# Attention stacks and value tiles written from SBUF to SBUF instead of through a DRAM scratch

## Chip, cores and metric

One core of one Trainium2 chip. The metric is the device time of one execution in microseconds (us), median of three runs. Beside it one execution was taken with the hardware profiler; its trace is what the rows below come from.

## What is computed

One transformer layer with a mixture of experts, in float32, on x of 16 sequences x 256 tokens x 128 channels:

```
qkv = layernorm(x) @ W_attn + b_attn            # 16 heads of 8 channels
q, k = rope(q), rope(k)                         # the angle depends on the head, not on the position
att = softmax(where(causal, q k^T / sqrt(8), -inf))
x = x + (att v) @ W_proj + b_proj
gate = top2_softmax(layernorm(x) @ Wg + bg)     # 6 experts, 2 chosen
x = x + sum_e gate_e * (gelu(layernorm(x) @ W1_e + b1_e) @ W2_e + b2_e)
```

## The kernel before

The 16 sequences are worked in 8 pairs p of two sequences b (512 tokens). The engines' programs are written out by hand, one list for each engine, with semaphores between them. One step of the PE list (`step`, L1133) holds, woven together: the rest of pair p's attention, the front part of pair p+1 (normalise, transpose, q, k and v), and the experts of pair p-1 (`up`, L1107, `lower`, L1120). Each engine works strictly in the order of its list, so a wait holds up all that stands behind it.

**Stacks.** The rotation is folded into the weights once at the start (`rotate`, L904), so q and k come from one matmul each as 128 rows (head, channel) x 512 tokens. Each is cut into three bfloat16 parts whose sum carries float32 accuracy: the first part by ACT (L571), the rest by DVE (L729, L731), the third part by POOL (L443). A score is the sum of six products of parts, and these lie under each other in the contraction: in `q_stack` and `k_stack` each half r of the heads has 64 rows, of which 6 x 8 = 48 hold (term, channel), and 8 heads x 512 tokens in the free direction. To get from 128 rows (head, channel) to rows (term, channel), SP writes the six parts to DRAM (`front`, L364 to L373), waits for all of them, and reads them back in 12 transfers with 8 KB for each row (`stack`, L355, called in `back`, L379). There are two stacks of each kind, for odd and even pairs.

**Maxima.** PE computes the scores once for their row maxima (`maxima`, L976), DVE reduces them (L746), cuts the 128 x 32 maxima into three bfloat16 parts (L757 to L763), PE transposes these (L1012) and ACT copies them to `maxT` (L577). ACT then issues two transfers of 12 KB (`shift`, L581, L586), which put them as three further rows under the 48 of `q_stack`, against rows of ones in `k_stack`. The second computation of the scores (`score`, L1015) so yields them with the maximum taken off. It waits for these transfers at its first unit of each sequence (L1019): `score(p, 5)` for b = 1. ACT takes the exponential (L597), PE multiplies with the values (`value`, L1040), POOL adds up the probabilities (L482).

**Values.** v comes out as 128 tokens x (4 tiles x 128). DVE adds the bias (L737); SP writes it to DRAM (L377) and reads it back four times (L390) as `v_four`: the same 32-row token blocks in each of four groups of 32 rows. POOL multiplies with a mask (`values`, L451, L457, twice per pair) so that row group i holds only the channels of head i of each four: `v_diag`.

**SP's queue** is one list as well: for each pair the six parts out, v out, 12 stack reads, 4 value reads, the load of x for the pair after next (L335), and the store of the pair before (L394), which waits for the last expert's sum. ACT's two transfers for the maxima go over ACT's own queue.

Of the kernel before, what the change touches and what calls it, by code (L numbers as in the profile page):

```python
# [36 lines left out]
P = 128  # L37
# [18 lines left out]
RUNS = ((0, 3, 0, 0), (3, 2, 0, 1), (5, 1, 0, 2))  # L56
TERMS = 6
DATA = TERMS * D
ROWS = DATA + 3
# [55 lines left out]
def layer_program(nc, x, w_attn, b_attn, w_proj, b_proj, wg, bg, w1, b1, w2, b2, const, out):  # L115
    with ExitStack() as ctx:
# [20 lines left out]
        wtmp = sb("wtmp", [P, 2 * C])  # L137
        bqk_row = sb("bqk_row", [1, 2 * C])
        bqk_tmp = sb("bqk_tmp", [1, 2 * C])
        bqk_rot = sb("bqk_rot", [1, 2 * C])  # L140
        bqk = sb("bqk", [P, 2])
        bv = sb("bv", [P, C])
        wp = sb("wp", [P, C])
# [28 lines left out]
        xnT = sb("xnT", [P, TOK])  # L172
        q_parts = sb("q_parts", [P, 3, TOK], BF16)
# [5 lines left out]
        v_tok = sb("v_tok", [P, TT, C])  # L179
        v_four = sb("v_four", [P, 2 * NJ, C])  # L180
        v_diag = sb("v_diag", [P, 2 * NJ, C])
# [47 lines left out]
        q_dram = nc.dram_tensor("q_scratch", [3, D, H, TOK], BF16).ap()  # L229
        k_dram = nc.dram_tensor("k_scratch", [3, D, H, TOK], BF16).ap()  # L230

        v_dram = nc.dram_tensor("v_scratch", [KB, P // KB, TT, C], F32).ap()


# [3 lines left out]
        pool_consts = sem("pool_consts")  # L238
        dve_consts = sem("dve_consts")
# [15 lines left out]
        xnT_ready = sem("xnT_ready")  # L255
        q_ps = sem("q_ps")
# [7 lines left out]
        parts_out = sem("parts_out")  # L264
        stack_in = [sem(f"stack_in{n}") for n in range(2)]
        v_out = sem("v_out")
        v_in = sem("v_in")
        v_diag_ready = sem("v_diag_ready")
# [44 lines left out]
        STACK_IN, SHIFT_IN = 16 * 2 * NR * len(RUNS), 16 * NR  # L313
# [4 lines left out]
        def pair_of(pairs, p):  # L318
            return pairs[p:p + 1].rearrange("a p t c -> (a p) t c")

# [9 lines left out]
        def _(sp):  # L330
# [24 lines left out]
            def stack(p):  # L355

                for r in range(NR):
                    for first, n, qn, kn in RUNS:
                        rows = slice(ROW0 * r + D * first, ROW0 * r + D * (first + n))
                        heads = slice(HS * r, HS * r + HS)  # L360
                        sp.dma_start(q_stack[p % 2][rows, :, :], q_dram[qn:qn + n, :, heads, :].rearrange("n d h t -> (n d) h t")).then_inc(stack_in[p % 2], 16)
                        sp.dma_start(k_stack[p % 2][rows, :, :], k_dram[kn:kn + n, :, heads, :].rearrange("n d h t -> (n d) h t")).then_inc(stack_in[p % 2], 16)

            def front(p):  # L364

                if p:
                    sp.wait_ge(stack_in[(p - 1) % 2], STACK_IN * ((p - 1) // 2 + 1))
                for n in range(3):
                    sem_of = (qk_first, qk_second, qk_third)[n]
                    sp.wait_ge(sem_of, 2 * p + 1)  # L370
                    sp.dma_start(q_dram[n].rearrange("d h t -> h d t"), q_parts[:, n, :]).then_inc(parts_out, 16)
                    sp.wait_ge(sem_of, 2 * p + 2)
                    sp.dma_start(k_dram[2 - n].rearrange("d h t -> h d t"), k_parts[:, n, :]).then_inc(parts_out, 16)  # L373
                sp.wait_ge(v_ready, p + 1)
                if p:
                    sp.wait_ge(v_in, 16 * G * p)
                sp.dma_start(v_dram.rearrange("s q t c -> q s (t c)"), v_tok[:, :, :]).then_inc(v_out, 16)  # L377

            def back(p):  # L379

                sp.wait_ge(parts_out, 96 * p + 96)
                if p > 1:
                    sp.wait_ge(scores, NSP * (p - 1))
                    sp.wait_ge(max_psum, NMP * (p - 1))
                stack(p)

                sp.wait_ge(v_out, 16 * p + 16)
                reuse(sp, v_diag_ready, 2 * p)
                for i in range(G):
                    sp.dma_start(v_four[KB * i:KB * i + KB, :, :], v_dram.rearrange("s q t c -> s (q t) c")).then_inc(v_in, 16)  # L390
# [5 lines left out]
            def step(p):  # L396
                if p + 1 < PAIRS:
                    front(p + 1)
                    back(p + 1)
# [6 lines left out]
            sp.wait_ge(pool_consts, 7)  # L406
            back(0)
            load_x(1)
            sp.wait_ge(pool_consts, 9)
# [7 lines left out]
        def _(pool):  # L417
# [4 lines left out]
            pool.memset(neg_one[:, :], -1.0).then_inc(pool_consts, 1)  # L422
            pool.wait_ge(pool_consts, 5)
# [14 lines left out]
            def front_third(p):  # L438

                reuse(pool, parts_out, 96 * p)  # L440
# [9 lines left out]

            def values(p, b):  # L451

                pool.wait_ge(v_in, 16 * G * (p + 1))
                reuse(pool, pv, NVP * (p - 1) + NVU * (b + 1))
                half = slice(b * NJ, b * NJ + NJ)
                mine = v_four[:, :, :].rearrange("p (q s t) c -> p s q t c", q=P // KB, s=2)[:, b]
                pool.tensor_tensor(v_diag[:, half, :].rearrange("p (t q) c -> p q t c", q=P // KB), mine,  # L457
                                   head_of[:, None, None, :].to_broadcast([P, P // KB, TT // 2, C]), ALU.mult).then_inc(v_diag_ready, 1)
# [25 lines left out]
            def step(p):  # L484
                loads, more, prev = p + 2 < PAIRS, p + 1 < PAIRS, p > 0
                add_keys(p, 0, 0, 1)
                values(p, 1)
                add_keys(p, 0, 1, 4)
# [10 lines left out]
                if more:  # L499
                    values(p + 1, 0)  # L500
# [14 lines left out]
            two_ones = float(np.array([0x3F803F80], np.uint32).view(np.float32)[0])  # L515
            pool.wait_ge(x_center, 1)
            for r in range(NR):
                pool.memset(k_stack[0][ROW0 * r + KB:ROW0 * r + ROWS, :, :].bitcast(F32), two_ones).then_inc(pool_consts, 1)
            pool.wait_ge(pool_consts, 7)
            front_third(0)  # L520
            pool.wait_ge(qk_third, 2)
            for r in range(NR):
                pool.memset(k_stack[1][ROW0 * r + KB:ROW0 * r + ROWS, :, :].bitcast(F32), two_ones).then_inc(pool_consts, 1)
            pool.wait_ge(pool_consts, 9)
            pool.wait_ge(loaded_c, 16 * NC_DMA)
            pool.wait_ge(loaded_w, 16 * NW_DMA)
            residual(0)
            values(0, 0)
# [8 lines left out]
        def _(act):  # L537
# [20 lines left out]

            def keep_x(p):

                act.wait_ge(x_loaded, 16 * p + 16)
                reuse(act, x_added, p)
                nc.scalar.activation(x_keep[:, :, :], xs[:, :, :], ACT.Copy).then_inc(x_kept, 1)

            def front_qk(p, n):

                ready, parts, ps = ((q_ps, q_parts, up_ps[1]), (k_ps, k_parts, up_ps[0]))[n]
                if n == 0:
                    reuse(act, parts_out, 96 * p)
# [55 lines left out]
            def step(p):  # L625
# [52 lines left out]
            front_qk(0, 1)  # L678
            keep_x(0)
# [23 lines left out]
        def _(dve):  # L703
# [18 lines left out]
            def front_qk(p, n):  # L722

                rest, parts, ps = ((q_rest, q_parts, up_ps[1]), (k_rest, k_parts, up_ps[0]))[n]
                if n == 0:
                    reuse(dve, qk_third, 2 * p)
                    reuse(dve, parts_out, 96 * p)
# [5 lines left out]
            def front_v(p):  # L733

                dve.wait_ge(v_ps, p + 1)
                reuse(dve, v_out, 16 * p)
                nc.vector.tensor_tensor(v_tok[:, :, :], up_ps[1][:, :].rearrange("p (t c) -> p t c", t=TT),  # L737
                                        bv[:, None, :].to_broadcast([P, TT, C]), ALU.add).then_inc(v_ready, 1)
# [165 lines left out]
            def rotate(dst, tmp, src, rows, n):  # L904
# [7 lines left out]
                nc.vector.tensor_tensor(dst, dst, tmp, ALU.add).then_inc(rot_step, 1)  # L912
# [4 lines left out]
            rotate(bqk_rot[:, :], bqk_tmp[:, :], bqk_row[:, :], 1, 0)  # L917
            rotate(wqk[:, :], wtmp[:, :], wa[:, 0:2 * C], P, 4)
# [7 lines left out]
            dve.wait_ge(loaded_w, 16 * NW_DMA)  # L926
            front_v(0)
# [18 lines left out]
        def _(pe):  # L946
# [23 lines left out]
            def front_v(p):  # L970
                pe.wait_ge(qk_rest, 2 * p + 1)
                for t in range(TT):
                    last = mm(up_ps[1][:, t * C:t * C + C], xnT[:, t * P:t * P + P], wa[:, 2 * C:3 * C], start=True, stop=True)
                last.then_inc(v_ps, 1)

            def maxima(p, b, lo, hi, banks=(max_ps,)):  # L976

                for u in range(lo, hi):
# [17 lines left out]
                    for m in range(n):  # L996
                        for r in range(NR):
                            rows = slice(ROW0 * r, ROW0 * r + DATA)
# [16 lines left out]
            def score(p, n):  # L1015
# [13 lines left out]
                for j, off, g in SCORE_UNITS[u]:  # L1029
                    w = T - KB * j  # L1030
                    for r in range(NR):
                        rows = slice(ROW0 * r, ROW0 * r + ROWS)
# [7 lines left out]
            def value(p, k):  # L1040
# [3 lines left out]
                if u == 0:  # L1044
                    pe.wait_ge(v_diag_ready, 2 * p + b + 1)

                    pe.wait_ge(y_ready, 2 * p + 1) if b else reuse(pe, xl_ready, p)
                for j, off, gg in SCORE_UNITS[u]:
                    for r in range(NR):
                        g = NR * r + gg  # L1050
                        last = mm(att[KB * g:KB * g + KB, KB * j:T], v_diag[:, b * NJ + j, KB * g:KB * g + KB],  # L1051
# [244 lines left out]
```

## Time and profile before

| | us |
|---|---|
| median of 3 runs | 683.78 (679.8 to 684.81) |
| the profiled execution | 683.16 |
| its span, first to last instruction | 681.3 |

| engine | busy us | share of the span |
|---|---|---|
| PE (matmul) | 436.0 | 64% |
| DVE | 304.3 | 45% |
| POOL | 298.2 | 44% |
| ACT | 266.5 | 39% |

The mean granted clock of TensorE was 0.804 of full speed. The time is 683.16 us for this execution, of which 681.3 us lie between the first and the last instruction; the rest, 1.9 us, lies around it. Steps of pairs take 74 to 78 us each in the middle of the span. No engine is busy all the time, so what sets the time is the chain of waits, and the rows further down show it.

### The profile page before, as it was taken

How to read it: one execution, taken by the hardware profiler on the slowest of the kernel's cores; microseconds unless marked ns; L12 is line 12 of the kernel's file. 1: busy time of each engine (PE TensorE's matmuls, PEld its weight loads, DVE VectorE, ACT ScalarE, POOL GpSimd, SP SyncE). 2: the span in 40 equal slices, each digit the busy share in tenths (PEclk: the TensorE clock that was granted, in tenths of full speed). 3: DMA queues.
4: the chain of work that ended last, by engine and by line, in shares of the span. 5: the costliest groups of instructions: out<-in, count | busy, mean ns of one | idle time of the engine just before them, and what ended most of it. 6: DMA issues, size and time to landing. Idle time of an engine off the chain costs nothing.

```text
span 681.3 us, 16439 instructions
## 1 busy us (share of the span) xinstructions
PE 436.0 (64%) x7007; PEld 297.3 (44%) x7007; DVE 304.3 (45%) x687; ACT 266.5 (39%) x369; POOL 298.2 (44%) x300
## 2 busy tenths in 40 slices
PE   3025407591787638891787638781878648887887
PEld 2012203261464515561464425551564526555666
DVE  4233406580467307470367316560467226552632
ACT  2104102451547225551547225650636234535442
POOL 3414406452296306752197307842387307722314
PEclk9655657597799859897799859995888768767979
DMA  5860780049001940049001840058002820000000
GB/s 163 141 86 2 121 111 5 3 102 116 19 3 42 140 70 4 18 98 118 21 3 45 140 68 3 18 115 113 11 2 57 136 43 2 19 1 4 2 17 15
DMA packets 24817, 37.43 MB, mean 55 GB/s; under 512 B 3093, under 2 KB 21032, under 8 KB 22184
## 3 DMA queue, kind: packets, MB, share of 16 engines
q1 hardware_dynamic: 23880, 35.99, 30.4%
q8 instruction: 55, 0.90, 0.6%
q10 hardware_dynamic: 864, 0.39, 0.3%
q14 instruction: 18, 0.15, 0.1%
HBM read 25.49 MB, written 10.49 MB: 53 GB/s over the span
## 4 chain that ended last, share of the span: by engine, by line
PE 32%; DMA 24%; DVE 20%; ACT 9%; POOL 7%; issue 6%; ACTq 1%; SPq 1%; POOLq 0%; DVEq 0%
DMA q_stack<-maxT 21%; PE down L1129 7%; PE up L1117 7%; DVE neg_max L746 7%; POOL p_sum L482 5%; ACT xn L541 3%; DMA k_stack<-k_scratch 3%; PE att L1051 2%; PE max L993 2%; PE max L1001 2%; PE att L1068 2%; DVE rsum L790 2%; ACT L597 2%; PE score L1034 1%; PE att L1061 1%
## 5 line engine op out<-in xcount | busy, mean ns | idle before, releaser
L482 POOL TENSOR_TENSOR p_sum<-p_sum,probs 128x256 f32<-128x256 f32 (+2 forms) x120 | 108.0, 900 | 89.2 <-ACT probs L597 74.8
L597 ACT ACTIVATE probs<-score 128x1024 f32<-128x1024 f32 (+1 forms) x80 | 75.1, 938 | 173.5 <-PE score L1034 171.5
L746 DVE TENSOR_REDUCE neg_max<-max 128x4 f32<-128x1024 f32 (+3 forms) x93 | 97.2, 1045 | 70.2 <-PE max L1001 70.0
L482 POOL TENSOR_TENSOR p_sum<-probs 128x896 f32<-128x896 f32 x15 | 31.4, 2091 | 171.2 <-ACT probs L597 171.2
L1129 PE MATMUL down<-w_sb,hidden 128*128 128x128 f32 x720 | 102.8, 302 | 3.2 <-ACT hidden L603 3.2
L1129 PEld LDWEIGHTS down<-w_sb,hidden 128*128 128x128 f32 x720 | 94.7, 212 | 12.0 <-ACT hidden L603 8.2
L1027 PE MATMUL score<-mask_k,ident_b 64*32 64x96 bf16 (+2 forms) x896 | 20.4, 211 | 109.0 <-DMA q_stack<-maxT 104.6
L603 ACT ACTIVATE hidden<-up,b_col 128x512 f32<-128x512 f32 x87 | 58.9, 687 | 67.6 <-PE up L1117 67.3
L467 POOL TENSOR_TENSOR acc<-acc,y_w 128x512 f32<-128x512 f32 x48 | 61.7, 1285 | 52.4 <-DVE y_w L855 52.4
L855 DVE TENSOR_TENSOR y_w<-down,combine 128x512 f32<-128x512 f32 x45 | 30.8, 685 | 97.9 <-PE down L1129 97.9
L1051 PE MATMUL att<-probs,v_diag 128*32 128x256 f32 (+7 forms) x1024 | 58.7, 319 | 23.9 <-ACT probs L597 22.4
L1027 PEld LDWEIGHTS score<-mask_k,ident_b 64*32 64x32 bf16 x896 | 10.2, 91 | 132.3 <-DMA q_stack<-maxT 106.9
L769 DVE COPY p_sum<-probs 128x128 f32<-128x128 f32 x16 | 13.4, 836 | 113.7 <-ACT probs L597 113.7
L1051 PEld LDWEIGHTS att<-probs,v_diag 128*32 128x32 f32 x1024 | 32.0, 115 | 51.1 <-ACT probs L597 25.6
L993 PE MATMUL max<-mask_q,ident_b 64*64 64x128 bf16 (+1 forms) x372 | 26.1, 271 | 39.6 <-DMA k_stack<-k_scratch 26.1
L577 ACT ACTIVATE maxT<-max 24x512 bf16<-24x512 bf16 x16 | 9.4, 587 | 101.7 <-PE max L1012 101.7
L457 POOL TENSOR_TENSOR v_diag<-v_four,cst 128x1024 f32<-128x1024 f32 x16 | 37.7, 2358 | 23.8 <-DMA v_four<-v_scratch 23.8
L1117 PE MATMUL up<-x_h,w_h 128*128 128x512 f32 x87 | 46.3, 532 | 2.0 <-DVE v_tok L737 1.9
L1034 PE MATMUL score<-q_stack,k_stack 51*32 51x256 bf16 (+7 forms) x2048 | 39.7, 251 | 0.1
L993 PEld LDWEIGHTS max<-mask_q,ident_b 64*64 64x64 bf16 x372 | 10.8, 106 | 63.5 <-issue 35.2
L1117 PE MATMUL up<-x_l,w_h 128*128 128x512 f32 x87 | 38.3, 440 | 0.0
L1117 PE MATMUL up<-x_h,w_l 128*128 128x512 f32 x87 | 38.0, 437 | 0.0
(145 smaller groups left out, 709.2 us busy)
## 6 DMA issues: line engine op xcount, KB each, us to landing
v_four<-v_scratch SPq DMA_DIRECT2D x32, 256.0 KB, 15.2
q_scratch<-q_parts SPq DMA_DIRECT2D x24, 128.0 KB, 2.3
k_scratch<-k_parts SPq DMA_DIRECT2D x24, 128.0 KB, 2.3
q_stack<-q_scratch SPq DMA_DIRECT2D x16, 192.0 KB
k_stack<-k_scratch SPq DMA_DIRECT2D x16, 192.0 KB
xs<-L_attn_x SPq DMA_DIRECT2D x8, 256.0 KB, 18.8
v_scratch<-v_tok SPq DMA_DIRECT2D x8, 256.0 KB
q_stack<-q_scratch SPq DMA_DIRECT2D x16, 128.0 KB
```

The costliest lines, as they stand in the source:

```text
L457: pool.tensor_tensor(v_diag[:, half, :].rearrange("p (t q) c -> p q t c", q=P // KB), mine, head_of[:, None, None, :].to_broadcast([P, P / ...
L467: pool.tensor_tensor(acc[:, :, :], acc[:, :, :], y_w[:, e % 2, :, :], ALU.add).then_inc(combined, 1)
L482: pool.tensor_tensor(total, sofar, new, ALU.add).then_inc(key_sums, 1)
L597: nc.scalar.activation(probs[:, u, :, 0:WIDTHS[u]], score_ps[:, :, 0:WIDTHS[u]], ACT.Exp, scale=SCALE).then_inc(exps, 1)
L603: nc.scalar.activation(hidden[:, n % HIDS, :], banks[n % len(banks)][:, :], ACT.Gelu, bias=b1_col[:, n:n + 1]).then_inc(gelus, 1)
L746: nc.vector.tensor_reduce(neg_max[:, b * NQ + qt, :].rearrange("p (r m) -> p r m", r=NR)[:, :, m:m + n], banks[u % len(banks)][:, :, 0:n * ...
L855: nc.vector.tensor_tensor(y_w[:, e % 2, :, :], banks[e % len(banks)][:, :].rearrange("p (t c) -> p t c", t=TT), combine[:, :, e:e + 1].to_ ...
L993: mm(ps[QB * i:QB * i + QB, r, 0:n * keys].rearrange("p (n k) -> p n k", n=n)[:, :, keys - QB:keys], ident_b[half, half], mask_q[half, 0:n ...
L1034: last = mm(score_ps[KB * i:KB * i + KB, r, off:off + w], k_stack[p % 2][rows, G * g + i, b * T + KB * j:b * T + KB * j + KB], q_stack[p % ...
L1051: last = mm(att[KB * g:KB * g + KB, KB * j:T], v_diag[:, b * NJ + j, KB * g:KB * g + KB], probs[:, u, r, off:off + T - KB * j], start=(j = ...
L1117: last = mm(banks[n % len(banks)][:, :], ww[:, e, c * P:c * P + P], xx[:, :], start=(m == 0), stop=(m == 2))
L1129: last = mm(banks[e % len(banks)][:, t * C:t * C + C], hidden[:, (e * CH + c) % HIDS, t * P:t * P + P], w2_sb[:, e * CH + c, :], start=(c ...
```

## The change

The DRAM scratch tensors go, and `v_four` with POOL's multiplication. Stack rows are ordered so that partition 8 d + t of a half holds channel d of term t (t = 0 to 5), row 6 of each eight holds a maximum (channels 0 to 2) or zero, and row 7 zero; `k_stack` has ones in rows 6 and 7. For this the columns of the folded weights are put in the order (half, channel, head), so that the eight source rows of one target row lie together. SP writes each term of each stack straight from the part in SBUF: 12 transfers of 128 KB, 16 target rows, 128 pieces of 1 KB. One more transfer copies the zero rows 7 over the rows 6, which still hold the maxima of the pair two before. The contractions take all 64 rows of a half (48 and 51 before).

For the values DVE writes v with the bias straight into four copies, of which copy i has only the columns of head i of each four and zeros elsewhere (set once by POOL); SP writes copy i into row group i of `v_diag`: 4 transfers of 256 KB in pieces of 2 KB. `v_diag` is held twice. So that 32 target rows come from 128 lying together, ACT copies the transposed x in another column order first (`xnT_v`, 128 x 512), and PE's v matmuls read that copy. The queues of the transfers stay: SP for stacks and values, ACT for the maxima.

```diff
-            def stack(p):
-                for r in range(NR):
-                    for first, n, qn, kn in RUNS:
...
-                        sp.dma_start(q_stack[p % 2][rows, :, :], q_dram[qn:qn + n, :, heads, :].rearrange("n d h t -> (n d) h t")).then_inc(stack_in[p % 2], 16)
-                        sp.dma_start(k_stack[p % 2][rows, :, :], k_dram[kn:kn + n, :, heads, :].rearrange("n d h t -> (n d) h t")).then_inc(stack_in[p % 2], 16)
+            def stack(p, stacks, parts, terms, n):
+                for t in range(TERMS):
+                    if terms[t] == n:
+                        sp.dma_start(stacks[p % 2][t:P:STEP, :, :], parts[:, n, :]).then_inc(stack_in[p % 2], 16)
 
             def front(p):
-                if p:
-                    sp.wait_ge(stack_in[(p - 1) % 2], STACK_IN * ((p - 1) // 2 + 1))
+                if p > 1:
+                    sp.wait_ge(scores, NSP * (p - 1))
+                    sp.wait_ge(max_psum, NMP * (p - 1))
+                else:
+                    sp.wait_ge(stacks_set, 2 * p + 2)
+                sp.dma_start(q_stack[p % 2][TERMS:P:STEP, :, :], q_stack[p % 2][TERMS + 1:P:STEP, :, :]).then_inc(stack_in[p % 2], 16)
                 for n in range(3):
                     sem_of = (qk_first, qk_second, qk_third)[n]
                     sp.wait_ge(sem_of, 2 * p + 1)
-                    sp.dma_start(q_dram[n].rearrange("d h t -> h d t"), q_parts[:, n, :]).then_inc(parts_out, 16)
+                    stack(p, q_stack, q_parts, Q_TERMS, n)
                     sp.wait_ge(sem_of, 2 * p + 2)
-                    sp.dma_start(k_dram[2 - n].rearrange("d h t -> h d t"), k_parts[:, n, :]).then_inc(parts_out, 16)
-                sp.wait_ge(v_ready, p + 1)
...
+                    stack(p, k_stack, k_parts, K_TERMS, n)
+            def values(p):
+                sp.wait_ge(v_ready, p + 1)
+                reuse(sp, pv, NVP * (p - 1))
+                for i in (0, 2, 1, 3):
+                    sp.dma_start(v_diag[p % 2][KB * i:KB * i + KB, :, :, :], v_tok[:, i, :, :]).then_inc(v_in, 16)
...
+            pool.memset(k_stack[0][:, :, :].bitcast(F32), two_ones).then_inc(stacks_set, 1)
+            pool.memset(q_stack[0][:, :, :].bitcast(F32), 0.0).then_inc(stacks_set, 1)
...
-            def values(p, b):
-                pool.wait_ge(v_in, 16 * G * (p + 1))
-                reuse(pool, pv, NVP * (p - 1) + NVU * (b + 1))
...
+            pool.memset(v_tok[:, :, :, :], 0.0).then_inc(v_set, 1)
             front_third(0)
...
+            pool.memset(k_stack[1][:, :, :].bitcast(F32), two_ones).then_inc(stacks_set, 1)
+            pool.memset(q_stack[1][:, :, :].bitcast(F32), 0.0).then_inc(stacks_set, 1)
...
+            def front_v(p):
+                reuse(act, v_ps, p)
+                act.wait_ge(xnT_ready, p + 1)
+                nc.scalar.activation(xnT_v[:, :].rearrange("c (t s q) -> c t q s", t=TT, s=KB),
+                                     xnT[:, :].rearrange("c (t q s) -> c t q s", t=TT, s=KB), ACT.Copy).then_inc(xv_ready, 1)
...
-                    act.dma_start(q_stack[p % 2][ROW0 * r + DATA:ROW0 * r + DATA + 3, :, b * T:b * T + T].rearrange("o (hp i) t -> o hp i t", i=2),
+                    act.dma_start(q_stack[p % 2][ROW0 * r + TERMS:ROW0 * r + TERMS + 3 * STEP:STEP, :, b * T:b * T + T].rearrange("o (hp i) t -> o hp i t", i=2),
                                  maxT[rows, :, b * T:b * T + T]).then_inc(shift_in[b], 16)
...
                     front_qk(p + 1, 0)
                     front_qk(p + 1, 1)
+                    front_v(p + 1)
...
-                nc.vector.tensor_tensor(v_tok[:, :, :], up_ps[1][:, :].rearrange("p (t c) -> p t c", t=TT),
-                                        bv[:, None, :].to_broadcast([P, TT, C]), ALU.add).then_inc(v_ready, 1)
+                nc.vector.tensor_tensor(out, up_ps[1][:, :].rearrange("p (a i d) -> p i a d", i=G, d=D),
+                                        bv_t[:, :, :].rearrange("p t (g i d) -> p i (t g) d", i=G, d=D), ALU.add).then_inc(v_ready, 1)
```

## Rows read from the trace of the kernel before

**Rows 1.** The page's chain that ended last, by engine and by line.

```profile
PE 32%; DMA 24%; DVE 20%; ACT 9%; POOL 7%; issue 6%; ACTq 1%; SPq 1%; POOLq 0%; DVEq 0%
DMA q_stack<-maxT 21%; PE down L1129 7%; PE up L1117 7%; DVE neg_max L746 7%; POOL p_sum L482 5%; ACT xn L541 3%; DMA k_stack<-k_scratch 3%; PE att L1051 2%; PE max L993 2%; PE max L1001 2%; PE att L1068 2%; DVE rsum L790 2%; ACT L597 2%; PE score L1034 1%; PE att L1061 1%
```

**Rows 2.** Waits: engine, line, released by: us in total, times, longest.

```profile
PE score L1027 <- DMA q_stack<-maxT: 104.6, 8, 20.1
```

**Rows 3.** Chain in order of time, step of pair 2: start, us, what.

```profile
229.19 0.75 ACTq L586
229.97 20.16 DMA q_stack<-maxT
```

**Rows 4.** PE's timeline at score(p, 5), pairs 0, 2, 6: start, us, [idle before].

```profile
102.13 0.25 PE L1027 MATMUL score<-mask_k,ident_b 64*32 64x64 bf16 x8 [20.08 <-DMA q_stack<-maxT]
...
233.12 3.26 PE L1129 MATMUL down<-w_sb,hidden 128*128 128x128 f32 x16
250.17 0.25 PE L1027 MATMUL score<-mask_k,ident_b 64*32 64x64 bf16 x8 [13.79 <-DMA q_stack<-maxT]
...
553.56 0.26 PE L1027 MATMUL score<-mask_k,ident_b 64*32 64x64 bf16 x8 [11.11 <-DMA q_stack<-maxT]
```

**Rows 5.** SP's timeline, step of pair 2: when its transfers were issued.

```profile
216.18 0.57 SPq L371 DMA_DIRECT2D q_scratch<-q_parts  x1
...
221.98 0.55 SPq L377 DMA_DIRECT2D v_scratch<-v_tok  x1
223.61 0.34 SPq L361 DMA_DIRECT2D q_stack<-q_scratch  x1
...
232.07 0.39 SPq L335 DMA_DIRECT2D xs<-L_attn_x  x1
```

**Rows 6.** DMA issues: queue, count, KB each, median us to landing.

```profile
q_scratch<-q_parts SPq DMA_DIRECT2D x24, 128.0 KB, 2.3
...
q_stack<-maxT ACTq DMA_DIRECT2D x32, 12.0 KB
```

**Rows 7.** Windows: length, busy of each engine, PE clock, DMA share, GB/s.

```profile
2.00:4.00 2.00, 0.00 (x0) 0.00 (x0) 0.39 (x2) 0.00 (x0) 0.00 (x0) 1.00 1.00 316
...
226.00:232.00 6.00, 3.75 (x104) 3.22 (x96) 2.13 (x6) 1.85 (x3) 0.00 (x0) 1.00 0.88 162
232.00:240.00 8.00, 3.62 (x32) 3.29 (x32) 0.69 (x1) 0.70 (x2) 3.94 (x4) 0.61 1.02 107
...
252.00:254.00 2.00, 2.00 (x9) 1.00 (x11) 0.21 (x1) 1.99 (x3) 0.00 (x0) 0.50 0.00 0
```

**Rows 8.** Timelines of ACT, PE and DVE around v, step of pair 2.

```profile
218.00 0.59 ACT L617 ACTIVATE combT<-down 6x512 f32<-6x512 f32 x1 [1.10 <-PE down L1097]
...
218.04 1.16 PE L973 MATMUL up<-wa,xnT 128*128 128x128 f32 x8
...
220.83 0.67 DVE L737 TENSOR_TENSOR v_tok<-up,bv 128x512 f32<-128x512 f32 x1
```

**Rows 9.** POOL by line and shape (busy, mean ns, idle before), and its timeline.

```profile
L457 POOL TENSOR_TENSOR v_diag<-v_four,cst 128x1024 f32<-128x1024 f32 x16 | 37.7, 2358 | 23.8 <-DMA v_four<-v_scratch 23.8
...
L518 POOL MEMSET k_stack<- 19x2048 f32 x2 | 3.7, 1852 | 0.1
...
218.59 1.17 POOL L443 TENSOR_TENSOR q_parts<-q_rest,q_parts 128x512 bf16<-128x512 f32 x1 [2.14 <-DMA q_scratch<-q_parts]
```

**Rows 10.** The start: SP's first part, then the chain in order of time.

```profile
15.33 0.63 SPq L371 DMA_DIRECT2D q_scratch<-q_parts  x1
...
26.42 18.27 DMA k_stack<-k_scratch
44.82 0.32 PE max L993 x3
55.26 2.22 DMA q_stack<-maxT
67.40 0.70 ACT q_parts L571
```

More of the change, by code:

```diff
@@ L52 @@
 SCALE = float(D) ** -0.5
-RUNS = ((0, 3, 0, 0), (3, 2, 0, 1), (5, 1, 0, 2))
+Q_TERMS = (0, 1, 2, 0, 1, 0)
+K_TERMS = (2, 1, 0, 1, 0, 0)
 TERMS = 6
-DATA = TERMS * D
-ROWS = DATA + 3
+STEP = 8
 CH = HID // P
@@ L178, in layer_program @@
         k_stack = [sb(f"k_stack{n}", [P, HS, TOK], BF16) for n in range(2)]
-        v_tok = sb("v_tok", [P, TT, C])
-        v_four = sb("v_four", [P, 2 * NJ, C])
-        v_diag = sb("v_diag", [P, 2 * NJ, C])
+        v_tok = sb("v_tok", [P, G, TT, C])
+        v_diag = [sb(f"v_diag{n}", [P, P // KB, TT, C]) for n in range(2)]
         neg_max = sb("neg_max", [P, 2 * NQ, HP])
@@ L398, in step @@
                     front(p + 1)
-                    back(p + 1)
+                    values(p + 1)
                 if p + 2 < PAIRS:
@@ L405, in _ @@
             front(0)
-            sp.wait_ge(pool_consts, 7)
-            back(0)
+            values(0)
             load_x(1)
-            sp.wait_ge(pool_consts, 9)
             for p in range(PAIRS):
@@ L485, in step @@
                 loads, more, prev = p + 2 < PAIRS, p + 1 < PAIRS, p > 0
-                add_keys(p, 0, 0, 1)
-                values(p, 1)
-                add_keys(p, 0, 1, 4)
+                add_keys(p, 0, 0, 4)
                 if more:
@@ L901, in step, with rotate @@
                 second_half(p)
-            def rotate(dst, tmp, src, rows, n):
+            def rotate(out, dst, tmp, src, rows, n):
                 sn = cst[0:rows, C_SIN:C_SIN + 2 * C].rearrange("p (m e) -> p m e", e=2)
@@ L911, in rotate @@
                 dve.wait_ge(rot_step, n + 3)
-                nc.vector.tensor_tensor(dst, dst, tmp, ALU.add).then_inc(rot_step, 1)
+                nc.vector.tensor_tensor(out.rearrange("p (m d s) -> p m s d", d=D, s=HS), dst.rearrange("p (m s d) -> p m s d", d=D, s=HS),
+                                        tmp.rearrange("p (m s d) -> p m s d", d=D, s=HS), ALU.add).then_inc(rot_step, 1)
             front_stats(0)
@@ L971, in front_v @@
                 pe.wait_ge(qk_rest, 2 * p + 1)
+                pe.wait_ge(xv_ready, p + 1)
                 for t in range(TT):
-                    last = mm(up_ps[1][:, t * C:t * C + C], xnT[:, t * P:t * P + P], wa[:, 2 * C:3 * C], start=True, stop=True)
+                    last = mm(up_ps[1][:, t * C:t * C + C], xnT_v[:, t * P:t * P + P], wa[:, 2 * C:3 * C], start=True, stop=True)
                 last.then_inc(v_ps, 1)
@@ L997, in maxima @@
                         for r in range(NR):
-                            rows = slice(ROW0 * r, ROW0 * r + DATA)
+                            rows = slice(ROW0 * r, ROW0 * r + ROW0)
                             for i in range(2):
@@ L1031, in score @@
                     for r in range(NR):
-                        rows = slice(ROW0 * r, ROW0 * r + ROWS)
+                        rows = slice(ROW0 * r, ROW0 * r + ROW0)
                         for i in range(G):
@@ L1050, in value @@
                         g = NR * r + gg
-                        last = mm(att[KB * g:KB * g + KB, KB * j:T], v_diag[:, b * NJ + j, KB * g:KB * g + KB],
+                        last = mm(att[KB * g:KB * g + KB, KB * j:T], v_diag[p % 2][:, j % G, 2 * b + j // G, KB * g:KB * g + KB],
                                   probs[:, u, r, off:off + T - KB * j],
```

72 lines of the change are left out of this document (26 added, 46 removed).

## The prediction

> **What bounds the kernel now.** I read the page's chain first: it gives no engine more than 32% of the span, and 24% to transfers, of which one kind alone, ACT's small ones that put the maxima into `q_stack`, holds 21% [rows 1], some 143 us. The waits name who pays: PE stood idle for 104.6 us in 8 waits at the first mask matmul of a score unit [rows 2]. The chain in order of time shows one such wait: ACT issues at 229.19, and the second 12 KB transfer lands 20.16 us after 229.97 [rows 3]. At the start, with nothing else under way, the same transfer took 2.22 us [rows 10]. So 18 of the 20 us are not its own work.
>
> SP's timeline says what else is under way. In pair 2's step the six parts go to DRAM from 216.18 on, the stack reads from 223.61, the value reads after these, the load of x at 232.07 [rows 5]. The windows show 162 GB/s from 226 to 232 and 107 from 232 to 240, with the DMA engines busy 0.88 and 1.02 of the time [rows 7]. ACT's transfer has a queue of its own and still lands only when that load has drained. I take this as the rule for the sum: it lands at the drain's end, and not before 2.2 us.
>
> PE's timeline shows what a shorter wait is worth. In pair 2 PE has work until 233.12 + 3.26 = 236.4, then stands 13.79 us until 250.17; in pair 0, without experts, it stands 20.08 from 82.05 on [rows 4]. The seven waits of pairs 0 to 6 are 20.1, 14.3, 13.8, 14.0, 13.2, 13.8 and 11.1, in sum 100.2 (first, third and last in rows 4); the other 4.4 of the 104.6 lie at the start, without traffic, and stay.
>
> **The change part by part.** The sum is made against the profiled execution, 683.16 us; the median of the runs, 683.78, is 0.6 higher, so nothing is adjusted.
>
> *Traffic.* Per pair there were 768 KB of parts and 256 KB of v out, 1,536 KB of stacks and 1,024 KB of values in, and 256 KB of x: 3,840 KB. Now it is 12 x 128 + 4 x 256 + 256 = 2,816 KB, or 2.88 MB (128 KB of zeros go ahead, when the queue is empty). The round trip goes too: the first stack transfer can leave with the first part, at 216.2, instead of 223.6, and SP no longer waits for all six parts. At about 0.57 us for an issue [rows 5], 16 transfers are issued by 225.9, in step with the parts and with v, which is ready at 221.5 [rows 8].
>
> How fast they run, from SBUF into 16 rows eight apart in pieces of 1 KB, no row shows. The nearest rows are the loads into 128 rows at 2 to 4 us, 316 GB/s, and the stack and value reads into few rows, 162 and 107 [rows 7]. I take 162, as the new targets are the same few rows, and keep the ends. At 162 the load drains 17.8 us after 216.8, at 234.6; at 316 the issuing decides, 225.9 + 2.3 [rows 6] = 228.2; at 107 it is 243.7.
>
> By the Trainium skill, "SBUF — State Buffer", section "Door 1: The DMA port swizzle", a partition's number decides its port, and rows eight apart reach only 8 of the 16. By that rule the 316 of [rows 7] would halve to an estimated 158 GB/s and the drain end at 235.0; the sum would be 565, against 560 by the load's row alone.
>
> *The wait of pairs 1 to 6.* 234.6 is before PE's arrival at 236.4, so the whole 80.1 us go. What is late next is PE itself with its work of 233 to 236, so the following work moves up by the whole wait: ACT, DVE and POOL have nothing to do in the idle stretch either (0.69 us of DVE, 0.70 of ACT, 3.94 of POOL from 232 to 240 [rows 7]). The margin is 1.8 us; it is gone under 147 GB/s.
>
> *Pair 0.* Its first part is ready at 68.1 [rows 10]; 0.6 + 17.8 later it is 86.5. PE comes at 82.05, so 4.4 of the 20.1 us stay, and 15.7 go. Together 95.8.
>
> *The start.* PE waits for the stacks until 44.82; the chain runs over the parts' writes, 12 issues and a last read of 18.27 us [rows 10]. The new stacks, 1.57 MB, start at 15.33 + 0.6 and take 9.7 us at 162 GB/s: 25.6 (issuing alone, 12 x 0.63 + 2.3, ends at 25.2). Gain 19 us; at 107 GB/s 14.2. What follows the stacks stays 10.4 us long up to the first transfer of maxima at 55.26 [rows 10]; the values have then landed.
>
> *The clock.* After the long wait PE runs at the granted clock 0.50, its lower level of 1.2 GHz, as from 252 to 254 [rows 7]; it has some 4 us of such work after 250.2, and the 3.26 of rows 4 before it. Where PE does not stop, the first 4 us may run at 2.4 GHz and take 2. ACT's chain shares this stretch, so I count 1 us for each of six pairs, 6 in all; bounds 0 and half of 7.3 for each, 22.
>
> *POOL.* 16 multiplications of 2.36 us go, 37.7 us [rows 9]. I count nothing: POOL stood 2.14 us idle before the third parts [rows 9], and its sums wait for ACT. The memsets grow from four of 1.85 us to five of the same free size, and the two new ones ahead run while x is loading. They cost nothing unless POOL comes late to the first statistics at 5 us.
>
> *ACT and DVE.* ACT has one copy more for each pair, about 0.6 us by the 512-column copy of rows 8. It fits into the 1.10 us in which ACT waited at that place, and it ends (217.5) before PE's v matmuls at 218.04 [rows 8]. Queued behind it are the combine rows and the experts' gelus; without cover it would cost 0.6 x 8 = 5 us. PE's new wait for the copy delays the values and the up matmuls behind it by the same, no more. DVE's v with its scattered order costs between nothing and double its 0.67 us [rows 8], so up to 5 us more, as PE's next up matmuls wait for it. I take 2 us for both (0 to 10). The contraction over 64 rows instead of 48 or 51 leaves the streamed columns as they are: 0.
>
> *The sum:* 683.2 - 95.8 - 19 - 6 + 2 = 564.
>
> **Rivals.**
>
> *B, part of the wait stays.* The new transfers run at the slow rate, 107 GB/s, as the value reads did. The drain ends at 243.7, 7.3 us after PE's arrival. Gain in pairs 1 to 6 80.1 - 6 x 7.3 = 36.3, in pair 0 102.1 - 95.6 = 6.5, at the start 14.2; cost 2, no gain of clock: 628. For it: no row shows a better rate into few rows over a longer stretch. Against it: those rows were pieces of 8 KB from DRAM, and the 768 KB of parts, in pieces of 1 KB, went out as fast as SP issued them.
>
> *C, the transfers run one after the other, and it gets slower.* Each takes its 2.3 us from issue to landing [rows 6], and 17 in a row take 39.1: the load drains at 255.9, 5.7 us later than now. Seven times that is 40, the start gains 1.3, cost 2: 724. It decides from 33.4 us of drain on, that is below 86 GB/s. Against it: six parts and v were issued between 216.18 and 222.5, and by 223.61 all six had landed, 7.4 us for six times 2.3 = 13.8 [rows 5, 6]; so they overlap. What remains for it is that source and target now both lie in SBUF, which no row shows.
>
> [...]
>
> *D, the change moves the load but not its end.* At 85 to 90 GB/s the small transfers still land at about 250, the start gains some 10 us, and ACT's and DVE's work may eat most of that: 678.
>
> **How the numbers follow.** The forecast (A) has 0.65: the rate taken is that of the same few rows, but the margin of 1.8 us is thin. B has 0.21, C 0.09, D 0.05. The time is A's, 564. The range reaches down to the bounds of A, 683.2 - 100.2 - 19.6 - 22 = 541, and up to B with all of the cost of ACT and DVE, 636; C and D lie outside. Faster by over 1% holds A, B and a small part of D: 0.87; within 1%, which is about what a measurement of this kernel can tell from no change, 0.04; slower by over 1% 0.09.
>
> **What would show it.** Right: ACT's transfers of b = 1 land 2 to 6 us after their issue; the waits of PE on them fall from 104.6 to under 12 us; the first maxima start at about 26 us; the step of a pair takes about 63 us instead of 77; SP's last value transfer is issued before 227 in the scale of pair 2; ACT's new copy has no idle PE behind it. Wrong: the small transfers still take over 8 us, with the DMA engines busy and under 147 GB/s (B), or over 20 (C); or they land soon and PE stands at another place for the same time, at exp, at the experts' gelus or at v; or the first maxima start later than 32 us.

## The result and the profile after

The changed kernel takes 557.81 us (median of 4 runs, 553.54 to 562.93) against 683.53 before (median of 4 as well); the ratio is 0.815, 95% interval [0.809, 0.821]. The profiled execution took 562.93 us with a span of 561.1; it lies over 1.5% above the fastest run, such slower runs count in the medians but not in the ratios, and where it matters a second profile of the same kernel (experiment 8: 558.95 us, span 557.1) stands beside it.

The page's chain of what ended last, by engine and by line, to set beside [rows 1]:

```profile
PE 43%; DVE 17%; ACT 13%; issue 10%; POOL 8%; DMA 4%; ACTq 2%; SPq 1%; POOLq 0%; DVEq 0%
PE down L1123 12%; DVE neg_max L735 7%; POOL p_sum L472 6%; PE up L1111 5%; PE att L1045 3%; DMA q_stack<-maxT 3%; ACT xn L519 3%; PE max L987 2%; ACT L582 2%; ACTq L571 2%; ACT probs L582 2%; PE max L995 2%; PE att L1062 2%; PE down L1098 2%; PE up L957 2%
```

The maxima's transfers fell from 21% of the chain to 3%, all transfers from 24% to 4%. PE's waits (us in total, times, longest), beside [rows 2]:

```profile
PE att L1045 <- ACT probs L582: 22.1, 8, 3.0
...
PE score L1021 <- DMA q_stack<-maxT: 10.9, 3, 6.4
PE max L987 <- DMA k_stack<-k_parts: 4.8, 1, 4.8
PE up L967 <- ACT xnT_v L541: 4.8, 8, 1.9
```

The 104.6 us of [rows 2] are 10.9 now. A new wait has come: PE stands 4.8 us for ACT's copy of the transposed x. PE's timeline at `score(p, 5)` of pairs 0 to 2 and 5, beside [rows 4], with the two lines ahead of it in pair 1:

```profile
68.08 0.25 PE L1021 MATMUL score<-mask_k,ident_b 64*32 64x64 bf16 x8 [6.45 <-DMA q_stack<-maxT]
...
120.51 0.65 PE L1045 MATMUL att<-probs,v_diag 128*32 128x96 f32 x16 [3.03 <-ACT probs L582]
121.10 3.17 PE L1123 MATMUL down<-w_sb,hidden 128*128 128x128 f32 x16
124.20 0.22 PE L1021 MATMUL score<-mask_k,ident_b 64*32 64x64 bf16 x8
...
186.90 0.25 PE L1021 MATMUL score<-mask_k,ident_b 64*32 64x64 bf16 x8 [0.34 <-DMA q_stack<-maxT]
...
436.08 0.25 PE L1021 MATMUL score<-mask_k,ident_b 64*32 64x64 bf16 x8
```

Of the seven waits (100.2 us) pair 0 keeps 6.45 and pair 2 keeps 0.34; the other five are gone. The chain in order of time gives the start (beside [rows 10]) and the two transfers that PE still met (beside [rows 3]):

```profile
22.58 2.85 DMA k_stack<-k_parts
...
25.57 0.32 PE max L987 x4
...
59.55 8.49 DMA q_stack<-maxT
179.40 7.45 DMA q_stack<-maxT
```

The first maxima start at 25.57 instead of 44.82. The small transfers still take 7 to 8 us where they meet other traffic; they are hidden by a hair. SP's timeline and the windows in pair 2's step, beside [rows 5] and [rows 7] (the first window of the second fence is of pair 0):

```profile
166.24 2.17 SPq L366 DMA_DIRECT2D q_stack<-q_parts  x3
...
173.63 0.61 SPq L366 DMA_DIRECT2D k_stack<-k_parts  x1
174.34 3.90 SPq L388 DMA_DIRECT2D v_diag<-v_tok  x4
178.34 0.56 SPq L342 DMA_DIRECT2D xs<-L_attn_x  x1
```

```profile
64.00:68.00 4.00, 0.00 (x0) 0.00 (x0) 0.00 (x0) 0.00 (x0) 0.00 (x0) 0.50 0.89 116
...
170.00:174.00 4.00, 3.83 (x47) 2.58 (x48) 2.60 (x5) 2.34 (x4) 3.40 (x4) 1.00 0.74 204
...
182.00:186.00 4.00, 3.81 (x31) 3.74 (x32) 0.00 (x0) 0.14 (x1) 2.67 (x3) 0.50 1.10 142
```

While stacks move, the rate is 204 GB/s with the DMA engines busy 0.74 of the time, so SP's issuing paces them (0.61 us for each 128 KB, which is 215 GB/s at most); while values and x drain, it is 116 to 142 with the engines busy 0.89 and 1.10 of the time. If the landing at 186.85 is taken as the drain's end, the 2.88 MB of a pair went at 144 GB/s from 166.8 on.

By stages, `score(p, 5)` to `score(p, 5)`, the spans before and after differ thus (us):

| stage | before | after | gain |
|---|---|---|---|
| to the first maxima | 44.82 | 25.57 | 19.3 |
| to score(0, 5) | 57.31 | 42.51 | 14.8 |
| six steps to score(6, 5) | 451.43 | 368.00 | 83.4 |
| to the end | 127.74 | 125.02 | 2.7 |
| span | 681.3 | 561.1 | 120.2 |

A step takes 61.3 us on average (75.2 before). In the second profile the first maxima start at 25.59, pair 0 keeps 6.17 us of its wait, pair 2 nothing, and the six steps take 364.46 us.

### The profile page after: what moved, and what is told of

The parts are those of the page before. It is cut to its first block, busy times and chain, and to the rows that moved or that the text cites. A ratio compares the mean times of both kernels' runs of the same rounds, so it can differ in the third digit from the quotient of the medians.

```text
span 561.1 us, 16367 instructions
## 1 busy us (share of the span) xinstructions
PE 430.1 (77%) x7007; PEld 297.1 (53%) x7007; DVE 302.2 (54%) x688; ACT 273.1 (49%) x377; POOL 264.0 (47%) x285
## 4 chain that ended last, share of the span: by engine, by line
PE 43%; DVE 17%; ACT 13%; issue 10%; POOL 8%; DMA 4%; ACTq 2%; SPq 1%; POOLq 0%; DVEq 0%
PE down L1123 12%; DVE neg_max L735 7%; POOL p_sum L472 6%; PE up L1111 5%; PE att L1045 3%; DMA q_stack<-maxT 3%; ACT xn L519 3%; PE max L987 2%; ACT L582 2%; ACTq L571 2%; ACT probs L582 2%; PE max L995 2%; PE att L1062 2%; PE down L1098 2%; PE up L957 2%
## 5 line engine op out<-in xcount | busy, mean ns | idle before, releaser
L1123 PE MATMUL down<-w_sb,hidden 128*128 128x128 f32 x720 | 108.8, 314 | 3.2 <-ACT hidden L588 3.2
L1123 PEld LDWEIGHTS down<-w_sb,hidden 128*128 128x128 f32 x720 | 100.5, 223 | 12.8 <-ACT hidden L588 7.8
L1045 PE MATMUL att<-probs,v_diag 128*32 128x256 f32 (+7 forms) x1024 | 59.6, 324 | 23.2 <-ACT probs L582 22.1
L1111 PE MATMUL up<-x_h,w_h 128*128 128x512 f32 x87 | 43.2, 497 | 2.7 <-ACT hidden L588 2.6
L1028 PE MATMUL score<-q_stack,k_stack 64*32 64x256 bf16 (+7 forms) x2048 | 38.1, 242 | 0.5 <-issue 0.5
L995 PE MATMUL max<-k_stack,q_stack 64*64 64x256 bf16 (+3 forms) x992 | 36.3, 246 | 0.0
L1111 PE MATMUL up<-x_l,w_h 128*128 128x512 f32 x87 | 35.3, 406 | 0.0
L1111 PE MATMUL up<-x_h,w_l 128*128 128x512 f32 x87 | 35.0, 402 | 0.0
L1021 PE MATMUL score<-mask_k,ident_b 64*32 64x96 bf16 (+2 forms) x896 | 20.0, 206 | 15.8 <-DMA q_stack<-maxT 10.9
L779 DVE RECIPROCAL rsum<-att 128x256 f32<-128x256 f32 x16 | 28.1, 1754 | 6.7 <-PE att L1055 6.7
```

Source lines behind the costliest of these rows:

```text
L995: last = mm(ps[QB * i:QB * i + QB, r, m * keys:m * keys + keys], q_stack[p % 2][rows, s, b * T + QB * qt:b * T + QB * qt + QB], k_stack[p ...
L1028: last = mm(score_ps[KB * i:KB * i + KB, r, off:off + w], k_stack[p % 2][rows, G * g + i, b * T + KB * j:b * T + KB * j + KB], q_stack[p % ...
L1045: last = mm(att[KB * g:KB * g + KB, KB * j:T], v_diag[p % 2][:, j % G, 2 * b + j // G, KB * g:KB * g + KB], probs[:, u, r, off:off + T - K ...
L1111: last = mm(banks[n % len(banks)][:, :], ww[:, e, c * P:c * P + P], xx[:, :], start=(m == 0), stop=(m == 2))
L1123: last = mm(banks[e % len(banks)][:, t * C:t * C + C], hidden[:, (e * CH + c) % HIDS, t * P:t * P + P], w2_sb[:, e * CH + c, :], start=(c ...
```

## The experiments

Two theories go through most of them. *Drain:* the maxima's transfers land when the load in SP's queue has drained, whatever queue they are on themselves. *Turns:* they pass piece by piece beside that load, so that the size of the other pieces counts, not the length of the queue.

**1. Stacks alone.** Values through DRAM and POOL's mask as before, no copy of the transposed x.

```diff
-                    sp.dma_start(v_diag[p % 2][KB * i:KB * i + KB, :, :, :], v_tok[:, i, :, :]).then_inc(v_in, 16)
...
+                sp.dma_start(v_dram.rearrange("s q t c -> q s (t c)"), v_tok[:, :, :]).then_inc(v_out, 16)
+                sp.wait_ge(v_out, 16 * p + 16)
...
+                    sp.dma_start(v_four[KB * i:KB * i + KB, :, :], v_dram.rearrange("s q t c -> s (q t) c")).then_inc(v_in, 16)
```

> Stacks from SBUF as in the changed kernel, values through DRAM and POOL's mask as before. Theory (drain: the maxima's transfers land when SP's load has drained): stacks drain by about 227 in the scale of pair 2, v out and 1.28 MB of values and x after it until 236 to 238, so PE waits 0 to 3 us for each of pairs 1 to 6 and about 6 for pair 0; the first maxima start at 26 us; 565 to 590 us. Rival (each half gives half): the wait falls by about half only, 7 us for each pair, 610 to 630 us.

Measured 560.34 us, ratio 0.819 [0.811, 0.826]: all of the gain, within what can be told, and less time than the 565 to 590 expected. PE waited for the maxima 4.7 us at the start and 1.0 in pair 0, and nowhere else. In pair 0 that is less than the 6.45 of the changed kernel. The load moves faster here: in pair 2's step SP issued the value reads at 178.61 and x at 180.66, and from 180 to 184 us values and x moved at 238 GB/s with the DMA engines busy 1.01 of the time, against 116 to 142 in the changed kernel, which brings the values from SBUF in smaller pieces. Whether the source or the pieces make this difference was not tried. The drain theory is not exact to the end of the load: in that step the maxima had landed when PE took them at 184.07, and the DMA engines were still busy 0.76 and 0.68 of the time in the two us from 184 to 186.

**2. Values alone.** Stacks through DRAM with the old rows.

> Values from SBUF as in the changed kernel, stacks through DRAM as before. Drain theory: stack reads from 223.6 on (scale of pair 2) last until about 236, values and x 9 us more, so PE still waits about 8 us for each of pairs 1 to 6 and 14 for pair 0, and the first maxima stay at about 44 us: 635 to 655 us. Rival (turn by turn with the pieces, so that only the 8 KB pieces of the stack reads hold the small transfers): they land with the last stack read, waits of 0 to 2 us, 585 to 605 us.

Measured 653.68 us, ratio 0.955 [0.947, 0.964]. PE waited 14.7 us in pair 0 and 10.0 to 11.0 in each of pairs 1 to 6; the first maxima started at 42.51. The turns theory is off by 50 us. With the new stacks in place the values' part adds nothing that shows; without them it gives 28 us, 22 of them in PE's waits for the maxima (82.6 us, 104.6 before).

**3. One more megabyte.** Four value transfers more per pair, into a spare tile.

```diff
...
+                for i in (0, 2, 1, 3):
+                    sp.dma_start(v_spare[KB * i:KB * i + KB, :, :, :], v_tok[:, i, :, :]).then_inc(more_in, 16)
...
```

> The changed kernel with four more value transfers of 256 KB per pair into a spare tile, issued ahead of the load of x; nothing reads them. Drain theory: 1 MB more at 130 to 190 GB/s puts the landing 6 to 8 us later, waits of 4 to 7 us for each of pairs 1 to 6 and 13 for pair 0: 590 to 605 us. Rival (turn by turn with pieces of 2 KB, whatever the length of the queue): the landing moves by under 2 us, 556 to 570 us.

Measured 605.16 us, ratio 0.888 [0.879, 0.896]. Chain and PE's timeline of this run:

```profile
192.77 13.13 DMA q_stack<-maxT
```

```profile
75.87 0.25 PE L1027 MATMUL score<-mask_k,ident_b 64*32 64x64 bf16 x8 [8.77 <-DMA q_stack<-maxT]
...
205.94 0.26 PE L1027 MATMUL score<-mask_k,ident_b 64*32 64x64 bf16 x8 [7.03 <-DMA q_stack<-maxT]
```

Pieces of the same size, more of them: the landing in pair 2's step went from 7.45 to 13.13 us after the issue, and PE waits 4.7 to 7.0 us in each of pairs 1 to 6. The landing follows the length of the queue: drain holds, turns falls. At the start, too, the first score came to wait 9.8 us (4.1 before).

**4. The old kernel, values held back.** First until the maxima have been copied, then, in a second run, until their transfers have landed.

```diff
+                reuse(sp, maxT_ready, 2 * p)
                 for i in range(G):
```

```diff
+                reuse(sp, shift_in[1], SHIFT_IN * p)
                 for i in range(G):
```

> The kernel before, in which SP holds the four value reads and the load of x back until the maxima of the running pair have been copied (the point at which ACT issues its transfers); nothing else changes. Drain theory: only the stack reads, 1.57 MB from 223.6 on, are in front, until about 236, so the waits of pairs 1 to 6 fall from 13.4 to 0 to 3 us, pair 0 to 6; the start stays: 590 to 610 us. Rival (turn by turn with 8 KB pieces, or the values then come too late for the next step): waits stay above 8 us or turn up at v_diag or at the statistics, 640 us or more.

Measured 682.76 us, ratio 0.999 [0.995, 1.003]: no difference. The drain theory's 590 to 610 us missed; the rival's 640 or more came, with waits of 12.1 to 14.8 us in pairs 1 to 6. But the hold moved next to nothing. In pair 2's step of the kernel before, ACT issued from 229.19 on [rows 3] and SP the value reads at this moment:

```profile
229.65 2.33 SPq L390 DMA_DIRECT2D v_four<-v_scratch  x4
```

The same two in this run, from its chain and from SP's timeline:

```profile
230.99 0.74 ACTq L587
...
231.49 2.27 SPq L391 DMA_DIRECT2D v_four<-v_scratch  x4
```

In both, the value reads follow ACT's first issue by 0.5 us, and in this run the second small transfer landed 19.63 us after its issue. So this run alone decides between no theories; the second one holds the reads for longer.

> The kernel before, in which SP holds the four value reads and the load of x back until the running pair's transfers of maxima have landed, so that they meet the stack reads alone. Drain theory: 1.57 MB of stack reads end about 238 in the scale of pair 2, the waits of pairs 1 to 6 fall from 13.4 to 1 to 4 us, pair 0 to about 7, the start stays, and values and x, then 10 us later, are still in time: 605 to 630 us. Rival (the stack reads in 8 KB pieces are what holds the small transfers, whatever comes behind them): waits stay above 8 us, 650 us or more.

Measured 628.02 us, ratio 0.917 [0.913, 0.922]. With the stack reads alone in front, PE waits 4.4 to 7.2 us in pairs 1 to 6 and 13.6 in pair 0. So value reads that another queue gets half a microsecond behind the small transfers do hold them, which the drain theory has to include. One line of code gives 55 us of the 125; with the old stack reads 52.1 us of waits stay, and the first maxima still start at 44.73.

**5. Stacks through DRAM into the new rows.** Six writes, a wait for all of them, 12 reads, everything else as changed.

```diff
...
-                        sp.dma_start(stacks[p % 2][t:P:STEP, :, :], parts[:, n, :]).then_inc(stack_in[p % 2], 16)
+                        sp.dma_start(stacks[p % 2][t:P:STEP, :, :], dram[n]).then_inc(stack_in[p % 2], 16)
...
```

> The changed kernel, except that the stacks go through DRAM again: six writes, a wait for all of them, 12 reads of 128 KB into the same rows eight apart, in pieces of 8 KB. Values stay in SBUF. If the round trip and the pieces make the difference: as with the values alone, first maxima at 38 to 43 us, waits of 7 to 11 us for each pair, 640 to 655 us. If the old target rows (24, 16 and 8 lying together) were the slow part and rows eight apart are better by themselves: waits of 2 to 5 us, 590 to 620 us.

Measured 562.56 us, ratio 0.824 [0.820, 0.828]: some 1% above the changed kernel, and below both forecasts, with the whole round trip, the bytes and the 8 KB pieces that the stacks had before. The first maxima start 6.0 us later (31.60, below); of the seven waits 0.7 us is left, in pair 0, with a new one of 2.4 us for the stacks behind it. So none of these was what held the old kernel. What is left in the stacks' transfers between this run and experiment 2 is where the 48 rows lie, how many a transfer has, and the order in DRAM.

**6. The same with the rows lying together.**

```diff
-                        sp.dma_start(stacks[p % 2][t:P:STEP, :, :], dram[n]).then_inc(stack_in[p % 2], 16)
+                        sp.dma_start(stacks[p % 2][16 * t:16 * t + 16, :, :], dram[n]).then_inc(stack_in[p % 2], 16)
...
```

> The run with stacks through DRAM (six writes, 12 reads of 128 KB in pieces of 8 KB, 16 target rows each), but the 16 target rows of a term lie together, rows 16 t to 16 t + 15, instead of eight apart; the zero rows are copied from 112 to 127 to 96 to 111. Bytes, pieces, source and number of rows are the same; the stacks hold their terms in the wrong rows, so the scores are not the reference's. If it is where the rows lie that sets the rate: the first maxima start at 40 us or later instead of 31.6, the drain runs at about 100 GB/s, PE waits 8 us or more for each pair, 630 to 690 us. If it is the number of rows of a transfer (16 each instead of 24, 16 and 8) or the place in DRAM: as with rows eight apart, 31 to 33 us and 557 to 570 us.

Measured 614.1 us, ratio 0.902 [0.897, 0.907], between the two forecasts; PE waits 2.8 to 8.5 us in each of pairs 0 to 6. The same window of both, while the stacks are read at the start (before the last two columns PE's clock; then DMA share and GB/s), first with rows eight apart (experiment 5), then together:

```profile
24.00:28.00 4.00, 0.00 (x0) 0.00 (x0) 0.32 (x1) 0.00 (x0) 1.44 (x1) 1.00 0.75 215
```

```profile
24.00:28.00 4.00, 0.00 (x0) 0.00 (x0) 0.00 (x0) 0.00 (x0) 0.47 (x1) 0.50 0.95 117
28.00:32.00 4.00, 0.00 (x0) 0.00 (x0) 0.00 (x0) 0.00 (x0) 0.00 (x0) 0.50 1.01 121
32.00:36.00 4.00, 0.00 (x0) 0.00 (x0) 0.00 (x0) 0.00 (x0) 0.00 (x0) 0.50 0.98 106
```

Same bytes, pieces, source and row count; 215 GB/s with the DMA engines busy 0.75 of the time, against 106 to 121 with the engines busy 0.95 to 1.01. PE's timeline has the first maxima at these times, in experiments 5, 6 and 2:

```profile
31.60 0.32 PE L994 MATMUL max<-mask_q,ident_b 64*64 64x128 bf16 x4 [10.87 <-DMA k_stack<-k_scratch]
```

```profile
36.48 0.32 PE L994 MATMUL max<-mask_q,ident_b 64*64 64x128 bf16 x4 [16.89 <-DMA k_stack<-k_scratch]
```

```profile
42.51 0.32 PE L992 MATMUL max<-mask_q,ident_b 64*64 64x128 bf16 x4 [22.89 <-DMA k_stack<-k_scratch]
```

Where the rows lie is 51.5 of the 91 us between experiments 5 and 2. The other 39.6, as far as the edits go, belong to the uneven transfers of 24, 16 and 8 rows or to the order in DRAM; which of the two was not tried. In the last 4 to 6 us of the drain in pair 2's step the DMA engines are busy 0.84 and 0.77 of the time in experiment 2 (230 to 236 us) and 1.12 and 1.03 here (206 to 210 us), which speaks for the uneven transfers but does not show it. By the Trainium skill, "SBUF — State Buffer", section "Door 1: The DMA port swizzle", 16 rows lying together reach 4 of the 16 ports and rows eight apart 8; at its 27.2 GB/s for each port the estimates are 109 and 218 GB/s. The trace agrees to within some 10%, with 106 to 121 and 215.

**7. POOL's multiplications put back**, on a spare tile.

> The changed kernel with POOL's two multiplications per pair put back at their old places, on a spare tile that nobody reads, without a wait of their own. Theory (they lie beside the path): within 1% of the changed kernel, 553 to 564 us. Rival (they are on POOL's path of probability sums): 2.36 us for each pair or each half, 575 to 596 us.

Measured 563.93 us, ratio 0.827 [0.821, 0.833]. The interval begins where that of the changed kernel ends and overlaps that of experiment 5, and the spans of the profiles are 557.5 here and 557.1 in the changed kernel's second one. So the multiplications cost between nothing and some 1%, not the 19 us or more of the rival; which of the two is left open.

**8. The changed kernel again, and three variants on the same chip.** The measure first.

> The changed kernel once more, on the chip of the next three runs, as their measure: 553 to 563 us.

Measured 558.58 us, ratio 0.813 [0.808, 0.817].

The copy of the transposed x in the other order:

```diff
-                nc.scalar.activation(xnT_v[:, :].rearrange("c (t s q) -> c t q s", t=TT, s=KB),
-                                     xnT[:, :].rearrange("c (t q s) -> c t q s", t=TT, s=KB), ACT.Copy)
+                nc.scalar.activation(xnT_v[:, :].rearrange("c (t s q) -> c t s q", t=TT, s=KB),
+                                     xnT[:, :].rearrange("c (t q s) -> c t s q", t=TT, s=KB), ACT.Copy)
```

> The changed kernel, whose copy of the transposed x reads in scattered order and writes in order; before it read in order and wrote 16 bytes apart, 1.12 us for 512 columns. If scattered writes are what costs: 0.6 us, PE's wait for it falls from 4.8 us to under 1, 553 to 556 us. If scattered order costs on either side: 1.1 us, no change.

Measured 559.44 us, ratio 0.814 [0.810, 0.818]; the copy took 1.10 us on average, as before (1.12), where the plain copy beside it takes 0.60. The scattered order costs on either side.

The maxima's transfers on SP's queue, behind values and x, and then between stacks and values:

```diff
                     load_x(p + 2)
+                shift(p, 1)
+                if p + 1 < PAIRS:
+                    shift(p + 1, 0)
                 if p:
                     store(p - 1)
```

```diff
                     front(p + 1)
+                shift(p, 1)
+                if p + 1 < PAIRS:
                     values(p + 1)
                 if p + 2 < PAIRS:
                     load_x(p + 2)
+                if p + 1 < PAIRS:
+                    shift(p + 1, 0)
```

In both, `shift` is the old loop of ACT, now issued by SP: for each pair, `shift(p, b)` waits for the copy of the maxima and issues its two transfers.

> The changed kernel with the maxima's transfers issued by SP, behind values and x, instead of by ACT. Drain theory: they land at the same end, and ACT is free 1.5 us earlier at each of them, so exp of unit 4 comes 1.5 us earlier, but PE then meets the drain: waits of 1 to 3 us, 548 to 562 us. Rival (a queue of their own lets them pass ahead): they land 4 us or more later, 575 us or more.

Measured 548.64 us, ratio 0.803 [0.800, 0.806], some 7 us below the changed kernel on the same chip by the ratios.

> The changed kernel with the maxima's transfers issued by SP between the stacks and the values, which wait in the same list. Drain theory: only stacks are ahead, so they land 2 to 3 us after their issue, pair 0's wait of 6.5 us falls to 0 to 1, and ACT is free 1.5 us earlier, so PE's wait for exp of unit 4 (22 us in 8) halves: 538 to 550 us. Rival (values issued right behind them still hold them, as queues are worked side by side): waits of 5 us and more, 560 us or more.

Measured 527.67 us, ratio 0.776 [0.771, 0.780], some 25 us below the changed kernel on the same chip by the ratios, and below the 538 to 550 expected. PE's waits and timeline in the second variant:

```profile
PE att L1057 <- ACT probs L594: 9.6, 7, 1.4
```

```profile
37.50 0.26 PE L1033 MATMUL score<-mask_k,ident_b 64*32 64x64 bf16 x8 [3.60 <-DMA q_stack<-maxT]
...
61.70 0.26 PE L1033 MATMUL score<-mask_k,ident_b 64*32 64x64 bf16 x8 [1.15 <-DMA q_stack<-maxT]
```

Behind the values, the transfers made PE wait 22.9 us in 8, and the run was still faster: ACT no longer spends 1.5 us on issuing two of them ahead of each exp, and PE's wait for that exp fell from 22.1 to 9.6 in both variants. Ahead of the values both gains come together, with 4.8 us of waits left for these transfers. The clock joins in. PE's timeline in pair 1's step, first in the changed kernel (its second profile), then in the second variant:

```profile
119.97 0.66 PE L1045 MATMUL att<-probs,v_diag 128*32 128x96 f32 x16 [3.03 <-ACT probs L582]
120.55 3.78 PE L1123 MATMUL down<-w_sb,hidden 128*128 128x128 f32 x16
```

```profile
116.51 0.43 PE L1057 MATMUL att<-probs,v_diag 128*32 128x96 f32 x16 [1.37 <-ACT probs L594]
116.87 2.05 PE L1135 MATMUL down<-w_sb,hidden 128*128 128x128 f32 x16
```

In the changed kernel PE stands 3.03 us for exp, the granted clock is 0.50 from 120 to 124 us, and the 16 `down` matmuls take 3.78 us; here it stands 1.37, the clock is 1.00 from 116 to 118, and they take 2.05. In pairs 1 to 6 this is the same each time, some 10 us together, of the 18 by which PE's busy time is lower (403.5 us against 421.5). The two spans differ by 31.9 us; how the rest of it divides was not worked out. In the same list the order of issue decided; between two lists, as experiment 4 showed, it did not.

## Why the prediction came out as it did

*Which wait binds, and what it is worth:* right. 95.8 us were to go from the seven waits, 93.4 went (100.2 less 6.45 and 0.34).

*Drain as the rule:* right, by experiments 2 and 3 and the second run of experiment 4; the load that counts includes what comes just behind the small transfers, though in experiment 1 they landed some 2 us before its end. The rival in which the transfers run one after the other (C) fell, as stacks ran at 204 GB/s.

*The start:* 19 us forecast, 19.25 measured; first maxima at 25.6 forecast, at 25.57 measured. There the issuing decided (12 at 0.62 us), not the rate of 162 from which the 25.6 came; by issuing alone the prediction had 25.2. That both gave nearly the same was luck.

*The rate:* this step failed, and its errors offset each other. It took 162 GB/s "as the new targets are the same few rows". They are not the same for the chip: rows eight apart took 188 to 215 GB/s (experiment 5), and the old rows 92 to 120 (experiment 2, 24 to 40 us). Where the rows lie is the largest part of the gain that an experiment traces to one property of the transfers (51.5 us), and the prediction saw the gain in fewer bytes and in the missing round trip, which for the stacks are worth some 1% by experiment 5. The values, on the other side, drained at 116 to 142, so a pair's load went at 144 GB/s instead of 162. The margin of 1.8 us was therefore none: PE met the landing within 0.34 us in pair 2, and 6.45 us in pair 0 instead of 4.4. The landing was to come 2 to 6 us after the issue; it took 7.45 and 8.49. With 144 GB/s, under the 147 named, and over 8 us in pair 0, the signs of rival B partly showed, but in pairs 1 to 6 PE came late enough for its waits to go all the same. That the time came within 1.1% of the 564 owes something to this luck.

*The clock, ACT, DVE and POOL:* together 4 us of gain were forecast (6 less 2), and 7.6 came (120.2 - 93.4 - 19.25); in the second profile it is some 11 (124.2 - 94.0 - 19.2). How much of it is the clock was not separated. The clock still falls at that place (0.50 from 182 to 186 us above): PE does stop there, 3.0 us for exp, so the condition "where PE does not stop" was not met. ACT's copy was mis-sized, 1.12 us instead of 0.6, and not covered: PE stood 4.8 us for it, where the prediction had none. DVE's v in scattered order costs nothing (0.68 us before and after). POOL's work, counted at nothing, may hold up to some 1% by experiment 7. The step of a pair came to 61.3 us for the 63 forecast.

## What to carry to other kernels

A transfer on the path waited here for the load of the other queue, though it is tiny and has a queue of its own: look at what drains beside it, and try it in the same list ahead of the load. When transfers into few rows are slow, ask first where the rows lie: spreading the 16 target rows over all 128 was worth 51.5 of 614.1 us, while leaving out the round trip through DRAM was worth some 1%. An engine that issues a transfer pays for it in its own list; taking 1.5 us away ahead of each exp was worth some 7 us here, though the transfers then came later.

## What was not expected of the hardware

Order of issue between two queues gave no precedence: in the first run of experiment 4 the 12 KB that ACT issued at 231.73 landed 19.63 us later, beside value reads that SP issued from 231.49 on; held back until the landing, these reads cost it much less. Transfers into 16 rows ran at 215 GB/s with the rows eight apart and at 106 to 121 with the rows lying together. Values and x came at 238 GB/s with the values from DRAM and at 116 to 142 with the values from SBUF in smaller pieces. A copy of 512 float32 columns on ACT took 1.1 us in scattered order, whichever side was scattered, against 0.60 for the plain copy beside it.
